# Routing beside the first attention batch: one buffer for the router rows, one-hot rows on VectorE, earlier weight loads, gates in the last batch

**Profiler page.** How to read it: one execution, slowest core, us unless ns; L and a number is a source line. 1 busy time by engine, 2 the same in 40 slices (tenths; PEclk the granted TensorE clock), 3 DMA queues, 4 the chain that set the end, 5 groups by cost and what they waited for, 6 DMA issues and landing times. The chain is left out here.

```text
span 1208.1 us, 18554 instructions
## 1 busy us (share of the span) xinstructions
PE 1002.6 (83%) x5163; PEld 641.1 (53%) x5203; DVE 675.7 (56%) x1739; ACT 437.0 (36%) x950; POOL 272.2 (23%) x462
## 2 busy tenths in 40 slices
PE   2473278998989989989989988739999999999997
PEld 1352135455555545545545555317667677676675
DVE  6373248438348348258248257047686686775862
ACT  1211033443443533533533632404433443434433
POOL 4005912112112112112112120531221221112000
PEclk9875599999999999999999999959999999999999
DMA  8403001111111111011111111410110110111000
GB/s 304 174 11 141 0 19 36 41 45 39 34 41 39 36 44 43 29 42 43 36 43 40 32 44 36 143 57 19 44 31 30 40 31 27 30 31 39 23 9 10
DMA packets 35503, 59.13 MB, mean 49 GB/s; under 512 B 7058, under 2 KB 29586, under 8 KB 34962
## 3 DMA queue, kind: packets, MB, share of 16 engines
q0 software_dynamic: 7584, 21.96, 6.5%
q1 hardware_dynamic: 26258, 23.18, 5.8%
q10 hardware_dynamic: 1632, 13.63, 2.9%
HBM read 41.26 MB, written 16.91 MB: 48 GB/s over the span
## 5 line engine op out<-in xcount | busy, mean ns | idle before, releaser
L760 ACT ACTIVATE shared<-bank 128x512 f32<-128x512 f32 x192 | 111.6, 598 | 119.8 <-PE bank L595 71.0
L650 PE MATMUL bank<-large,expert_work 128*128 x316 | 149.0, 594 | 4.4 <-ACT expert_work L786 1.5
L1048 DVE TENSOR_SCALAR expert_work<-bank 128x256 f32<-128x256 f32 x79 | 33.5, 425 | 200.7 <-PE bank L650 197.6
L1018 DVE TENSOR_REDUCE nmax<-bank 128x2 f32<-128x512 f32 (+1 forms) x192 | 119.4, 683 | 1.5 <-PE bank L541 1.5
L359 POOL COPY rows_no<-block_tokens 128x1 uint32 (+1 forms) x79 | 19.1, 242 | 431.8 <-PE bank L631 430.7
L796 ACT ACTIVATE expert_work<-expert_work 128x256 f32<-128x256 f32 x79 | 33.0, 417 | 191.5 <-DVE expert_work L1048 191.5
L1416 PE MATMUL bank<-xnT,large 128*128 128x256 f32 (+1 forms) x384 | 92.9, 382 | 0.0
L363 POOL DMA_INDIRECT rows_in<-normed_rows,rows_no x79 | 81.7, 1034 | 20.5 <-issue 17.9
L670 PE MATMUL bank<-w,expert_work 128*128 x316 | 83.2, 386 | 0.0
L650 PEld LDWEIGHTS bank<-large,expert_work 128*128 128x128 f32 x316 | 57.7, 190 | 42.3 <-issue 39.3
L593 PE MATMUL bank<-qT,kT 128*128 128x512 f32 x128 | 64.6, 505 | 10.5 <-DMA shift<-nmaxT 7.0
(11 more groups left out here) (247 smaller groups left out, 2091.1 us busy)
## 6 DMA issues: line engine op xcount, KB each, us to landing
expert_rows<-expert_work SPq DMA_DIRECT2D x79, 128.0 KB, 1.8
large<-in_w ACTq DMA_DIRECT2D x2, 4096.0 KB, 20.8
w<-in_w ACTq DMA_DIRECT2D x2, 2048.0 KB, 10.3
attention_rows<-s_sb SPq DMA_DIRECT2D x9, 256.0 KB, 2.1
large<-attention_rows SPq DMA_DIRECT2D x9, 256.0 KB, 3.3
normed_rows<-w SPq DMA_DIRECT2D x8, 256.0 KB, 2.5
out_x<-dout SPq DMA_DIRECT2D x8, 256.0 KB, 2.2
shift<-nmaxT SPq DMA_DIRECT2D x96, 6.0 KB
```

What stands on the lines that cost most here:

```text
L650: ins = pe.matmul(HB[:], rowsT[:, c * P:(c + 1) * P], w1[:, c, bass.ds(e * 2 * I, 2 * I)], start=False, stop=(c == KC - 1))
L760: act.activation(dst, S[f % 2][:], ACT.Exp, scale=float(HD0) ** -0.5).then_inc(s["probs"], 1)
L1018: V.tensor_reduce(dst, src, AX.X, ALU.max, negate=True).then_inc(s["row_max"], 1)
```

**Old kernel.**

| | before |
|---|---|
| median of three runs | 1208.5 us (1208.43 to 1208.58) |
| profiled execution, its own time | 1209.9 us |
| its span | 1208.1 us |
| granted TensorE clock, mean | 0.949 |
| TensorE busy | 1002.6 us (83%) |
| VectorE busy | 675.7 us (56%) |
| ScalarE busy | 437.0 us (36%) |
| GpSimd busy | 272.2 us (23%) |

**Computes.**

```python
t = xf * rsqrt(mean(xf * xf) + EPS) * norm_w        # xf: layer norm of x, 2048 rows of 256
logits = t @ gate_w.T + gate_b                      # 16 experts
vals, idx = top_k(logits, 4)
gates_k = softmax(vals)
G = zeros((M, E)).at[rows, idx].set(gates_k)
h = einsum('mh,eoh->emo', t, w1) + b1
act = a * sigmoid(ALPHA * a) * (b + 1.0)            # a, b: clipped even and odd columns of h
y = einsum('emi,edi->emd', act, w2) + b2
delta = einsum('me,emd->md', G, y)
```

**Patch.**

- All 16 tiles of router rows t lie in one buffer, and ScalarE scales them in place; the waits for earlier stores of t are gone.
- GpSimd's loop over the numbers is gone; VectorE makes them, just ahead of the lanes of the same chunk. The lanes compare f16 with f16. Both have four buffers in place of two.
- ScalarE no longer waits for x before it issues w1, and it issues w2 after the logits rather than after the rows are placed.
- SyncE waits for the shift constants after the stores of t, not before.
- The routing's steps stand at other ticks. The softmax and the gates move to the last batch, twelve steps behind its experts.
- Some small tensors are carved from other tiles.

```diff
-    ROUTE_AT = {0: 1, 1: 2, 2: 2, 3: 2, 4: 1, 7: 1, 35: 1, 37: 1, 40: 1, 43: 1, 46: 1, 48: 1, 50: 1}
+    ROUTE_AT = {0: 1, 1: 1, 2: 2, 3: 2, 4: 1, 5: 1, 8: 1, 14: 1, 34: 1, 44: 1, 48: 1, 52: 1, 56: 1, 60: 1}
...
+        GATES_LATER = 12
...
-        weighted = carve(2 * QT * D).rearrange("p (u i d) -> p u i d", u=2, i=QT)
-        t = carve(2 * QT * D).rearrange("p (u i d) -> p u i d", u=2, i=QT)
+        t = carve(NT * D).rearrange("p (n d) -> p n d", n=NT)
...
-        lanes = rows_in[:].rearrange("p u d -> p (u d)").bitcast(F16).rearrange("p (u k l) -> p u k l", u=2, k=TOPK)
-        numbers = work[:, 2:4, :].rearrange("p n i -> p (n i)")[:, 0:TOPK * BLOCKS].bitcast(F16).rearrange(
-            "p (u k l) -> p u k l", u=2, k=TOPK)
+        lane_of = work[:, 1, 0:NT * TOPK // 2].bitcast(F16).rearrange("p (n k) -> p n k", n=NT)
+        lanes = [part.bitcast(F16).rearrange("p (k l) -> p k l", k=TOPK)
+                 for part in (rows_in[:, 0, :], rows_in[:, 1, :], work[:, 0, :], work[:, 6, :])]
+        numbers = work[:, 2:5, :].rearrange("p n i -> p (n i)")[:, 0:2 * TOPK * BLOCKS].bitcast(F16).rearrange(
+            "p (u k l) -> p u k l", u=4, k=TOPK)
...
@@ SyncE @@
-            sp.wait_ge(s["shaped"], 1)
...
                         sp.dma_start(t_rows.rearrange("(i p) d -> p i d", p=P)[:, n:n + QT, :],
-                                     t[:, u]).then_inc(stored[u], 16)
-                    yield
-                    yield
+                                     t[:, n:n + QT, :]).then_inc(stored[u], 16)
+                    yield
+                    yield
+                sp.wait_ge(s["shaped"], 1)
...
@@ GpSimd @@
-            pool.wait_ge(s["placed"], 1)
-            for c in range(CHUNKS):
-                if c >= 2:
-                    pool.wait_ge(s["onehot_used"], c - 1)
-                for k in range(TOPK):
-                    ins = nc.gpsimd.tensor_scalar(numbers[:, c % 2, k, :], m["block_nos"][:], places_f[:, 1, c, k:k + 1],
-                                                  m["token_no"][:, c:c + 1], ALU.is_equal, ALU.mult)
-                ins.then_inc(s["numbers_made"], 1)
...
@@ TensorE @@
                 yield
+                yield
+                yield
                 for c in range(CHUNKS):
                     pe.wait_ge(s["lanes_made"], c + 1)
-                    pe.wait_ge(s["numbers_made"], c + 1)
                     for k in range(TOPK):
-                        ins = pe.matmul(YB[:, 0:BLOCKS], lanes[:, c % 2, k, :], numbers[:, c % 2, k, :],
+                        ins = pe.matmul(YB[:, 0:BLOCKS], lanes[c % 4][:, k, :], numbers[:, c % 4, k, :],
...
@@ ScalarE @@
-            for c in range(NT // CH):
-                act.wait_ge(x_in[c], 16)
             act.wait_ge(s["consts_in"], 16 * CONSTS)
...
-                        if pair:
-                            act.wait_ge(s["t_turned"], 2 * (pair - 1) + u + 1)
-                            act.wait_ge(stored[u], 16 * pair)
                         for i in range(QT):
                             n = (2 * pair + u) * QT + i
                             act.wait_ge(s["weighted"], n + 1)
-                            act.activation(t[:, u, i, :], weighted[:, u, i, :], ACT.Copy,
+                            act.activation(t[:, n, :], t[:, n, :], ACT.Copy,
                                            scale=mr[:, 2, n:n + 1]).then_inc(s["t_made"], 1)
...
-                yield
-                yield
-                act.wait_ge(s["placed"], 1)
+                act.wait_ge(s["logit_psum"], B)
+                act.wait_ge(s["shaped"], 1)
                 act.wait_ge(s["parts"], 3)
                 for u in range(2):
                     act.wait_ge(stored[u], 16 * (B // 2))
                 for k in range(KC):
                     act.dma_start(w2[:, k, :], a["w2"][k * P:(k + 1) * P, :]).then_inc(s["experts_in"], 16)
-                for _ in range(CHUNKS // 4):
-                    yield
-                act.wait_ge(s["exp_in"], 1)
-                act.activation(scratch, scratch, ACT.Exp).then_inc(s["exp_out"], 1)
...
+                    if last:
+                        for _ in range(GATES_LATER):
+                            yield
+                        act.wait_ge(s["exp_in"], 1)
+                        act.activation(scratch, scratch, ACT.Exp).then_inc(s["exp_out"], 1)
+                        yield
+                        yield
...
@@ VectorE @@
-                softmax()
...
+                dve.tensor_copy(lane_of, places[:, 0]).then_inc(s["placed"], 1)
                 dve.tensor_copy(places_f, places).then_inc(s["placed"], 1)
-                dve.wait_ge(s["placed"], 1)
+                dve.wait_ge(s["placed"], 2)
...
-                        if pair:
-                            dve.wait_ge(s["t_made"], 4 * (pair - 1) + 2 * u + 2)
                         for i in range(QT):
                             n = (2 * pair + u) * QT + i
-                            dve.scalar_tensor_tensor(out=weighted[:, u, i, :], in0=x[:, n, :], scalar=mr[:, 0, n:n + 1],
+                            dve.scalar_tensor_tensor(out=t[:, n, :], in0=x[:, n, :], scalar=mr[:, 0, n:n + 1],
                                                      in1=norm_w, op0=ALU.subtract, op1=ALU.mult).then_inc(s["weighted"], 1)
...
                 choose()
+                yield
                 yield
                 place()
                 yield
                 for ch in range(CHUNKS):
-                    if ch >= 2:
-                        dve.wait_ge(s["onehot_used"], ch - 1)
-                    V.tensor_tensor(lanes[:, ch % 2], m["lane_no"][:].unsqueeze(1).broadcast_to([P, TOPK, P]),
-                                    places_f[:, 0, ch, :].unsqueeze(2).broadcast_to([P, TOPK, P]),
+                    if ch >= 4:
+                        dve.wait_ge(s["onehot_used"], ch - 3)
+                    for k in range(TOPK):
+                        V.tensor_scalar(numbers[:, ch % 4, k, :], m["block_nos"][:], places_f[:, 1, ch, k:k + 1],
+                                        m["token_no"][:, ch:ch + 1], ALU.is_equal, ALU.mult)
+                    V.tensor_tensor(lanes[ch % 4], m["lane_no"][:].unsqueeze(1).broadcast_to([P, TOPK, P]),
+                                    lane_of[:, ch, :].unsqueeze(2).broadcast_to([P, TOPK, P]),
                                     ALU.is_equal).then_inc(s["lanes_made"], 1)
                     if ch % 4 == 3:
                         yield
                 dve.wait_ge(s["onehot_used"], CHUNKS)
                 V.tensor_copy(m["block_tokens"][:], YB[:, 0:BLOCKS]).then_inc(s["blocks_known"], 1)
                 name_experts()
                 yield
-                gates()
-                yield
...
+                    if last:
+                        for _ in range(GATES_LATER):
+                            yield
+                        dve.wait_ge(s["hidden"], 1 + BLOCKS)
+                        softmax()
+                        yield
+                        gates()
+                        yield
```

More of the change, by code:

```diff
@@ L187, in layer0 @@
                            "t_turned", "t_cols", "logit_psum", "mask_bf", "counted", "placed", "places",
-                           "lanes_made", "numbers_made", "onehot_used"] + counts)
+                           "lanes_made", "onehot_used"] + counts)
+        GATES_LATER = 12
         x_in = [ctx.enter_context(nc.semaphore(f"x_in{c}")) for c in range(NT // CH)]
@@ L200, in carve @@
             taken[0] += n
+            assert taken[0] <= spare.shape[1]
             return part if dt is None else part.bitcast(dt)
         b12, left, half = carve(2 * I + D), carve(2 * I + D), carve((2 * I + D) // 2, BF16)
-        weighted = carve(2 * QT * D).rearrange("p (u i d) -> p u i d", u=2, i=QT)
-        t = carve(2 * QT * D).rearrange("p (u i d) -> p u i d", u=2, i=QT)
+        t = carve(NT * D).rearrange("p (n d) -> p n d", n=NT)
         tT = carve(2 * KC * QT * P).rearrange("p (u k t) -> p u k t", u=2, k=KC)
@@ L208, in layer0 @@
         gate_w = carve(KC * E).rearrange("p (c e) -> p c e", c=KC)
-        gate_b = carve(E)
         step_f, shift_f = carve(P), carve(3 * P)
@@ L213, in layer0 @@
         w16 = carve(2 * NT).rearrange("p (w n) -> p w n", w=2)
[L214 to L221, removed]
         lg, top, mk, where, best, end = (m[n] for n in ("logits", "top", "chosen", "row_of", "row_list", "last_block"))
@@ L253, in layer0 @@
         ended = work[0:1, 2:7, :].rearrange("p n i -> p (n i)")[:, 0:BLOCKS * E].rearrange("p (n e) -> p n e", e=E)
+        spare, taken = ctx_sb[:].rearrange("p i n -> p (i n)"), [0]
+        marks = carve(NT * 8).rearrange("p (n w) -> p n w", n=NT)
+        repl = carve(NT * (E + 4)).rearrange("p (n e) -> p n e", n=NT)
+        mk_bf = carve(NT * E // 2, BF16)
+        cmp = carve(E * NT).rearrange("p (e n) -> p e n", e=E)
+        need, start = carve(E), carve(E)
+        before, ones = carve(P // 2, BF16), carve(P // 2, BF16)
+        multiples = carve(NT)
```

(21 more changed lines are left out.)

**Effect.** Run time went down by 3.4%.

The changed kernel takes 1166.8 us (median of four runs, 1164.9 to 1169.3); the kernel before, timed beside it, took 1208.5 us. The ratio is 0.966, with a 95% interval of 0.9637 to 0.9684: 41.7 us less. The profiled execution took 1169.3 us, its span 1167.5 us.

A forecast was written before the change was run, and what follows sets the result against it. The prediction held that no engine is full in the first attention batch, where TensorE waits for other engines. Gains of 15 + 37 less 2 us made 50 us, giving 1158 us, range 1140 to 1180.

The forecast's parts named there:

- The price of VectorE's rows: First attention batch: VectorE needs about 0.20 us per numbers row, at most 0.72 us for a chunk's lanes, 1.5 us a chunk.
- The feared case: VectorE needs 0.75 us per numbers row, which eats both gains; kernel about 1214 us; chance of slower 0.03.
- The key phase: First batch, first key score to last shift row: 70.4 us become about 27, 43 us gained, net 37.
- the split of the chunks: First batch: twelve chunks (18 us) made before the 18 key fills are done; the last four delay its end some 6 us.
- The wait for the stores: First batch: ScalarE's second-pair copies no longer idle 17.23 us for the first store of t; 15 us gained.
- the 2 us: First batch: of ScalarE's 17.23 us of idleness, about 2 us come back as other waits.
- The gates: Last batch: fifteen chained gate operations of about 0.42 us, some 6.5 us with an exponential, move in; 2 us lost.
- The second weight load: Load of the second expert weights: far from being needed either way, so no gain or loss.
- the first wait: First batch: ScalarE's second-pair copies waiting for the first store of t, beside the expert-weight load; 15 us gained.

**Why the prediction was right, and where it was wrong.**

**The main cause.** In the first batch TensorE stood behind one-hot products whose numbers rows GpSimd made in 48.1 us, and all sixteen chunks of them stood ahead of the eighteenth of the batch's 24 key fills (tiles of key scores). VectorE makes rows and lanes of all chunks in 25.0 us (87.14 to 112.17), and only eight chunks stand ahead of that fill. With the numbers rows alone put back on GpSimd the changed kernel takes 1188.5 us in place of 1166.8 us: 21.7 of the 41.7 us hang on that engine. In that run the first batch, from its first key score to its store, took 66.7 us, where the kernel before took 84.5 and the changed kernel 46.2. So of the 38.3 us won there, 20.5 are the engine's, and 17.8 were won with GpSimd's loop still 47 us long, by the new order of the steps and the four buffers, which no run separates. With the wait for the stores of the router rows alone put back the kernel takes 1176.6 us: 9.8 us hang on that wait. That leaves 10 of the 41.7 us: the 17.8, less what later parts of the kernel gave back.

**The price of VectorE's rows, right.** For VectorE, 0.20 us for a numbers row and 0.72 us for the lanes of a chunk were forecast, 1.5 us for a chunk. Measured were 0.94 us for four numbers rows, 0.69 us for the lanes, 1.45 us for a chunk. The feared case, that VectorE would need GpSimd's 0.75 us for a row and the kernel end slower, did not come.

**The key phase, right by luck, as a sum of two errors.** Forecast were 43 us gained up to the eighteenth key fill, for which the last shift row waits: placing, twelve chunks of VectorE's and handover, 27 us in place of 70.4. Behind it the last four chunks were to cost 6 us, 37 us net. From the first key score to the last shift row the time fell from 70.4 to 19.9 us, 50.5 us gained. Behind that row the batch then takes 26.3 us in place of 14.1, 12.2 us lost, twice the forecast; net 38.3 us. The step that failed is the split of the chunks: in the trace eight and not twelve stand ahead of the eighteenth fill, and eight and not four behind it. Of the 12.2 us, 8.1 lie ahead of the last context products, while VectorE makes the remaining chunks (until 112.17 us). The other 4.1 lie in the closing products, which run slow: the first of the last context products took 1.93 us in place of 1.07, the eight output products 3.78 in place of 1.99, at a granted clock of 0.69 over the whole stretch (1.00 before). With only one of four numbers rows made, the stretch shrank to 18.4 us at a clock of 0.85.

**The wait for the stores, right mechanism, wrong size.** The 17.2 us of ScalarE's idle time were read as a wait for the first store behind the 8 MB weight load, and 15 us of gain were forecast, since "about 2 us come back as other waits". The mechanism is shown: with that wait put back, the trace shows 17.85 us of idle time ended by the store. The failed step is the 2 us: the first key score came only 9.5 us earlier in the profiled execution, so 7.7 us came back. ScalarE's second pair still stood idle for 7.49 us, as VectorE now rotates the first queries before it scales that pair, and waits 8.71 us for the product of queries, keys and values. But that order is not the whole of it. With the second pair scaled first again, its copies started 6.1 us earlier and the first key score 1.6 us, which is within the 2.5 us by which that mark differs between executions of the same instructions. What holds the rest is not settled: TensorE ran at a granted clock of 0.50, the lower of its two levels, from 40 to 60 us and was busy 15.8 of those 20 us, which fits with its own work setting the pace, but no run changed its clock alone.

**The gates, wrong by half.** Moving softmax and gates into the last batch was forecast to cost 2 us there; the batch lost 3.9 us (87.4 us in place of 83.5). TensorE's wait for the third normalisation of the context grew from 0.77 to 4.97 us. The chain of gate operations, forecast at 6.5 us, took 11.7 us there (730.26 to 741.97). The forecast priced each operation at 0.42 us, and saw that a normalisation comes soon after, but not that GpSimd converts the next layer's weights in the same microseconds: one gate operation took 2.66 us in place of 0.42. That collision is not the whole of it: with the gates put back in the first batch, where they met no such pass, TensorE's wait for the third normalisation there still grew from 0.76 to 3.54 us; the chain took 8.5 us there. In that run the wait in the last batch fell back to 0.77 us, the batch to 82.3 us.

**The second weight load** was forecast to matter neither way. It was issued at 58.1 us in place of 103.1, and the lists of waits of the first batch name no engine that waited for it in either kernel.

The sum of the forecast was 15 + 37 - 2 = 50 us. By the traces it is 9.5 + 38.3 - 3.9, less 2.2 us from the second batch to the second-last and 1.1 us in layer 1: 40.6 us of span, 41.7 us by the medians. Of the 2.2 us, 1.7 lie in the second batch (91.3 us in place of 89.7). Its first eight products of queries, keys and values took 3.84 us, partly at a granted clock of 0.50, in place of 2.84 at 1.00; with the gates back in the first batch they took 2.84 us and the second batch 89.7. The 1.1 us are no more than scatter: from the last store to the end of the span the runs with the same layer 1 take 417.2 to 418.6 us, the kernel before 417.5. Of the 50 - 40.6 = 9.4 us that were missed, the first wait has 5.5 us, the gates 1.9 and the unforeseen losses 3.3, against 1.3 us more than forecast from the key phase.

**What to carry to other kernels.**

The price of a slow helper is the work that stands in program order behind the product that needs it, not the helper's busy share (23% here). How much of it stands ahead of the waiting work counts as much as its speed: with eight chunks ahead in place of sixteen, and more buffers, 17.8 us were won with the slow helper still at work. The lead where the wait ends (60 us) is not yet the lead of the stage (48 us). Before a wait of 17 us is counted as gained, look up what the engine will wait for next: here 7.5 us were idle again at once. Work moved into VectorE's idle time is priced by the consumer that follows it and by what GpSimd does in the same microseconds. And a difference of 2 us between two single traces is no result yet, where two executions of the same instructions differ by 2.5 us.

**What the runs showed of the hardware.**

A VectorE product with two inputs in SBUF stood still beside a 3.78 us `tensor_scalar` of GpSimd that had begun before it. In the changed kernel the first gate product took 2.66 us instead of 0.42, and ended 0.4 us before the recorded end of GpSimd's pass. With the wait for the stores put back the same product took 2.80 us, with one numbers row of four 2.55 us. In the run that only scaled the second pair of router rows ahead of the first rotation again, the chain of the gates met the pass three operations later, and another product was hit, while a reduction and a reciprocal with one input ran at their usual length beside the same pass:

```profile
728.40 0.42 DVE L827 TENSOR_TENSOR expert_work<-expert_work,chosen 128x256 f32<-128x256 f32 x1 [2.51 <-ACT expert_work L804]
728.86 0.42 DVE L828 TENSOR_REDUCE sums<-expert_work 128x16 f32<-128x256 f32 x1
729.31 0.25 DVE L829 RECIPROCAL sums<-sums 128x16 f32<-128x16 f32 x1
729.60 2.63 DVE L830 TENSOR_TENSOR expert_work<-expert_work,sums 128x256 f32<-128x256 f32 x1
732.27 0.42 DVE L832 TENSOR_TENSOR expert_work<-row_of,row_list 128x256 f32<-128x256 f32 x1
```

GpSimd's pass there ran from 728.84 to 732.62 us:

```profile
728.84 3.78 POOL L434 TENSOR_SCALAR large<-large 128x1408 f32<-128x1408 int32 x1 [7.91 <-DMA large<-in_wo]
```

The Trainium skill, "SBUF — State Buffer", section "Who interferes with whom", says that a VectorE instruction with two SBUF inputs contends with a GpSimd instruction that reads SBUF, and that one with at most one such input, outside the two-port modes, does not. The two traces agree: 2.66 and 2.63 us for the products, 0.42 and 0.25 us for the reduction and the reciprocal.

It is not always VectorE that gives way. With the numbers rows back on GpSimd a gate product began 0.01 us ahead of that pass: it took 0.43 us, and the pass 4.06 us in place of 3.78. And beside the short numbers rows it was GpSimd that lost. In the kernel before, the lanes, with two SBUF inputs, took 0.68 to 0.80 us, while a numbers row took 0.64 us with no lanes beside it (48 rows) and 1.15 us in the median with them (16 rows). So GpSimd's 0.75 us for a row (48.12 us for 64) is a mean over both kinds.

The lanes compare f16 with f16 now, where one input was f32. The 128x512 operation takes 0.68 to 0.70 us in the changed kernel, and 0.68 to 0.80 us in the kernel before, beside GpSimd's rows. With f16 lanes and the rows back on GpSimd it took 0.68 to 0.80 us as well, so no gain from the smaller type shows.

The same instructions ran at different speeds in two executions: the first 16 logit products took 1.96 us in the changed kernel's profile and 3.59 us in that of the run with the gates in the first batch, whose instructions up to there are the same; the first key score came 2.5 us later there (86.43 us). Such products take 3.59 us in the changed kernel too, from 41.59 us on, at a granted clock of 0.50. But at the first 16 the granted clock reads 1.00 in both profiles, so the slow start shows in the durations alone.
